# Delta-attention stage: the gated MLP half of each item moved half a round later on all engines

### Which function is being tuned?

```python
x = input_embeds.transpose(1, 0, 2)            # T=256, B=4, D=128 in the stand-alone form; 4 x 512 rows here
for l in range(2):
    h = rmsnorm(x, norm1_w[l])
    x = x + delta_attn(h, Wq[l], Wk[l], Wv[l], Wb[l], Wo[l], onorm_w[l])   # scan over 4 steps, 8 heads of 16
    h = rmsnorm(x, norm2_w[l])
    gy = h @ Wg[l]                              # 128 -> 2 x 352
    g, y = jnp.split(gy, 2, axis=-1)
    x = x + jax.nn.silu(g) * y @ Wd[l]          # 352 -> 128
x = rmsnorm(x, final_norm_w)
# inside delta_attn, per step: pred = S k; S += beta k (v - pred); o = S q; then rmsnorm(o) @ Wo
```

### What does the change do?

It reorders the lists of the four engines and leaves the arithmetic as it is. Scaling the rows by the second norm, turning them and copying the columns, which stood at the end of round r-1 for an item, stand at the head of the next round. The three gated blocks stand behind them, in the second half of the round. `down` is the last piece of TensorE's round, and the add of its result to U goes from the end of VectorE's round to the next round, behind the head factors. The copy of the normed output's columns moves ahead of the first norm's squares on ScalarE; GpSimd computes the factors of the first norm between two pieces of `outputs`. The orders that count the semaphores (TURNS, ADDS) follow.

```diff
-        TURNS = [z for r in ROUNDS for z in (("h", r + 1), ("o", r - 1), ("x", r - 1)) if item(z[1])]
+        TURNS = [z for r in ROUNDS for z in (("x", r - 2), ("h", r + 1), ("o", r - 1)) if item(z[1])]
...
-        ADDS = [z for r in ROUNDS for z in (("out", r - 1), ("mlp", r - 2)) if item(z[1])]
+        ADDS = [z for r in ROUNDS for z in (("mlp", r - 3), ("out", r - 1)) if item(z[1])]
...
             for r in ROUNDS:
                 if item(r):
                     sum_squares(r)
-                if item(r - 2):
-                    gated(r - 2, 0)
                 if item(r - 1):
                     sum_outputs(r - 1)
                 if item(r) or item(r - 1):
                     head_factors(r)
+                if item(r - 3):
+                    nc.vector.wait_ge(D5["wd_done"], r - 2)
+                    add_psum(r - 3, 2)
                 if item(r):
                     query_coefs(r)
+                if item(r - 1):
+                    scale_outputs(r - 1)
+                if item(r):
+                    key_factors(r)
                     key_coefs(r)
                     solve(r, 0)
-                if item(r - 2):
-                    gated(r - 2, 1)
-                if item(r):
-                    solve(r, 1)
                 if item(r - 1):
                     nc.vector.wait_ge(D5["wo_done"], r)
                     add_psum(r - 1, 1)
                 if item(r):
+                    solve(r, 1)
+                if item(r - 2):
+                    gated(r - 2, 0)
+                if item(r):
                     solve(r, 2)
                 if item(r - 2):
-                    gated(r - 2, 2)
+                    gated(r - 2, 1)
                 if item(r):
                     late_outputs(r)
                 if item(r - 3, LAST):
                     finish(r - 3)
                 if item(r - 2):
-                    nc.vector.wait_ge(D5["wd_done"], r - 1)
-                    add_psum(r - 2, 2)
+                    gated(r - 2, 2)
...
                 if item(r - 1):
                     square_outputs(r - 1)
                 if item(r - 2):
-                    silu(r - 2, 0)
+                    scale_rows("x", r - 2, D5["xh2_ready"])
+                    copy_cols(h2T, "x", r - 2, "r2w")
+                if item(r + 1):
+                    copy_cols(hT, "h", r + 1, "r1w")
+                if item(r - 1):
+                    copy_cols(oT, "o", r - 1, "onorm")
                 if item(r + 1):
                     nc.scalar.wait_ge(D5["u_ready"], rows_at(r + 1))
-                    copy_cols(hT, "h", r + 1, "r1w")
                     squares("h", r + 1)
-                if item(r - 2):
-                    silu(r - 2, 1)
...
+                if item(r - 2):
+                    silu(r - 2, 0)
+                    silu(r - 2, 1)
                 if item(r + 1):
                     project(r + 1)
                 if item(r - 1):
-                    copy_cols(oT, "o", r - 1, "onorm")
+                    nc.scalar.wait_ge(D5["u_ready"], u_at("out", r - 1))
+                    squares("x", r - 1)
                 if item(r - 2):
                     silu(r - 2, 2)
-                if item(r - 1):
-                    nc.scalar.wait_ge(D5["u_ready"], u_at("out", r - 1))
-                    squares("x", r - 1)
-                    scale_rows("x", r - 1, D5["xh2_ready"])
-                    copy_cols(h2T, "x", r - 1, "r2w")
...
                 plink(nc.gpsimd.tensor_tensor(o, spread(n, KQ_AT[0], C), u[:, 0:1].to_broadcast([P, C, H, DK]), ALU.mult))
+                if item(n + 1):
+                    factors("h", n + 1)
+                if item(n - 3, LAST):
+                    factors("f", n - 3)
                 nc.gpsimd.wait_ge(D5["step_ready"], (C - 1) * n + 1)
...
                 if item(r - 2):
-                    gated(r - 2, 0)
+                    turn("x", r - 2)
                 if item(r + 1):
                     turn("h", r + 1)
-                if item(r - 2):
-                    gated(r - 2, 1)
-                if item(r + 1):
-                    project(r + 1)
                 if item(r - 1):
                     turn("o", r - 1)
                 if item(r - 2):
-                    gated(r - 2, 2)
+                    gated(r - 2, 0)
...
                 if item(r - 2):
+                    gated(r - 2, 1)
+                if item(r + 1):
+                    project(r + 1)
+                if item(r - 2):
+                    gated(r - 2, 2)
                     down(r - 2)
-                if item(r - 1):
-                    turn("x", r - 1)
```

More of the change, by code:

```diff
@@ L1295, in head_factors, with scale_outputs, key_factors @@
                                                    op1=ALU.mult).then_inc(D5["h_ready"], 1)
[L1296 to L1302, removed]
+            def scale_outputs(m):
+                o = hk(XH5[:, :, m % JT, :])
+                nc.vector.tensor_tensor(o, o, ro.unsqueeze(3).to_broadcast([P, C, H, DK]), ALU.mult
+                                        ).then_inc(D5["o_ready"], 1)
+            def key_factors(n):
+                nc.vector.wait_ge(D5["h_ready"], 2 * n + 1)
+                nc.vector.tensor_tensor(gkf, hkf, rk, ALU.mult).then_inc(D5["h_ready"], 1)
             def query_coefs(n):
@@ L1533, in delta_pool @@
                     query_products(r)
-                if item(r + 1):
-                    factors("h", r + 1)
-                if item(r):
                     weighted_values(r)
-                if item(r - 3, LAST):
-                    factors("f", r - 3)
-                if item(r):
                     outputs(r)
+                else:
+                    if item(r + 1):
+                        factors("h", r + 1)
+                    if item(r - 3, LAST):
+                        factors("f", r - 3)
                 if item(r - 1):
```

### Where does the old version spend its time?

One profiled execution on the slowest core, in us unless ns is written; L12 is line 12 of the kernel. 1 busy time (PEld: TensorE's weight loads), 2 busy tenths in 40 slices (PEclk: granted clock), 3 DMA queues, 4 the chain that ended last, 5 costly groups with the idle time before them and its releaser, 6 DMA issues.

```text
span 907.8 us, 11056 instructions
## 1 busy us (share of the span) xinstructions
PE 608.4 (67%) x3404; PEld 484.9 (53%) x3404; DVE 562.5 (62%) x1435; ACT 347.2 (38%) x957; POOL 366.1 (40%) x442
## 2 busy tenths in 40 slices
PE   4187776178882777760599995366565656479997
PEld 4176775045671767660477882134444434257787
DVE  5655443848977454437798144966767784499712
ACT  1044443043530344431375514354444433256640
POOL 3167776442550677765400013444434431360000
PEclk9999999558785899995799997677878778789999
DMA  7821111200044111114103000000000000100301
GB/s 208 247 66 51 47 47 49 86 1 0 27 146 129 42 48 50 48 46 154 31 1 94 1 1 0 1 0 0 1 0 1 0 0 1 47 1 1 93 1 47
DMA packets 41104, 41.12 MB, mean 45 GB/s; under 512 B 5108, under 2 KB 30230, under 8 KB 41046
## 3 DMA queue, kind: packets, MB, share of 16 engines
q1 hardware_dynamic: 36054, 30.19, 11.0%
q0 software_dynamic: 4992, 10.23, 3.7%
HBM read 30.05 MB, written 10.35 MB: 45 GB/s over the span
## 4 chain that ended last, share of the span: by engine, by line
DVE 33%; PE 30%; POOL 18%; issue 8%; DMA 6%; ACT 5%; SPq 0%; DVEq 0%; POOLq 0%; ACTq 0%
POOL expert_outs L481 7%; POOL arena L477 7%; DMA arena<-expert_rows,arena 4%; PE bank L1596 4%; DVE nmax L955 4%; PE bank L1154 3%; PE bank L1125 3%; PE bank L1140 3%; PE bank L1105 2%; DVE XH L282 2%; DVE arena L1313 2%; PE bank L494 2%; DVE arena L1331 2%; DVE arena L1354 1%; PE bank L552 1%
## 5 line engine op out<-in xcount | busy, mean ns | idle before, releaser
L462 ACT ACTIVATE arena<-bank,arena 128x128 f32<-128x128 f32 x312 | 88.9, 368 | 162.6 <-PE bank L552 162.6
L477 POOL DMA_INDIRECT arena<-expert_rows,arena x78 | 82.7, 1061 | 75.5 <-DVE arena L384 52.4
L396 DVE COPY arena<-arena 128x1156 f32 x78 | 61.7, 791 | 64.0 <-DVE arena L408 53.0
L481 POOL DMA_INDIRECT expert_outs<-arena x78 | 85.7, 1099 | 35.8 <-issue 22.3
L552 PE MATMUL bank<-arena 128*128 128x128 f32 x624 | 86.7, 284 | 1.1 <-DVE arena L396 0.9
L561 PE MATMUL bank<-arena 128*128 128x128 f32 x624 | 83.1, 277 | 0.0
L552 PEld LDWEIGHTS bank<-arena 128*128 128x128 f32 x624 | 79.0, 198 | 1.7 <-DVE arena L396 1.7
L561 PEld LDWEIGHTS bank<-arena 128*128 128x128 f32 x624 | 77.0, 195 | 0.0
L256 POOL TENSOR_SCALAR rs<-mv 128x4 f32<-128x4 f32 x28 | 6.6, 237 | 166.6 <-DVE mv L240 166.6
L1596 PE MATMUL bank<-wd,arena 128*128 128x128 f32 (+1 forms) x192 | 36.9, 376 | 43.2 <-DVE arena L1354 43.2
L544 PE MATMUL bank<-ident,arena 128*128 128x128 f32 x78 | 26.0, 333 | 56.8 <-DMA arena<-expert_rows,arena 54.6
(11 more groups left out here) (289 smaller groups left out, 1554.2 us busy)
## 6 DMA issues: line engine op xcount, KB each, us to landing
arena<-in_L_ffn_w_dram SPq DMA_DIRECT2D x56, 256.0 KB, 4.5
expert_rows<-XH SPq DMA_DIRECT2D x16, 256.0 KB, 5.1
arena<-expert_outs SPq DMA_DIRECT2D x8, 512.0 KB, 6.8
arena<-expert_rows,arena POOLq DMA_INDIRECT x78, 2.6
expert_outs<-arena POOLq DMA_INDIRECT x78, 2.3
X<-in_L_attn_x_dram SPq DMA_DIRECT2D x4, 256.0 KB, 3.4
arena<-in_L_ffn_b_dram SPq DMA_DIRECT2D x16, 64.0 KB, 5.0
wraw<-in_L_ffn_w_dram SPq DMA_DIRECT2D x4, 256.0 KB, 7.7
```

What stands on the lines that cost most here:

```text
L396: nc.vector.tensor_copy(wcur[:, j % 3, :], experts[:, bass.ds(e, 1), :].squeeze(1)).then_inc(S["w_ready"], 1)
L462: nc.scalar.activation(hf[:, j % 2, m * P:(m + 1) * P], bank[j % 2][:, m * P:(m + 1) * P], ACT.Gelu, bias=wcur[:, j % 3, 2 * CH + m:2 * CH ...
L477: nc.gpsimd.indirect_dma_start(xg[:, j % 4, :], None, xrows[k], rows_of(j, rows_in)).then_inc(S[f"got{j % 4}"], 16)
L481: nc.gpsimd.indirect_dma_start(yrows[k], rows_of(j, rows_i), yo[:, j % 4, :], None).then_inc(S[f"put{j % 4}"], 16)
```

### What were the times without the change?

| | before |
|---|---|
| median of 3 runs | 910.05 us (909.73 to 910.39) |
| the profiled execution: time, span in the trace | 909.56 us, 907.8 us |
| TensorE matmul, busy | 608.4 us (67%) |
| VectorE, busy | 562.5 us (62%) |
| ScalarE, busy | 347.2 us (38%) |
| GpSimd, busy | 366.1 us (40%) |
| mean granted TensorE clock, share of full | 0.861 |

### What happened to the run time?

Run time went down by 0.79%.

| | before | after |
|---|---|---|
| median | 910.05 us (907.54 to 913.83, 5 runs) | 902.63 us (902.04 to 903.93, 5 runs) |
| ratio | 1 | 0.9921, 95% interval 0.9898 to 0.9943 |
| span in the trace | 907.8 us | 900.9 us |
| mean granted TensorE clock | 0.861 | 0.852 |

A forecast was written before the change was run, and what follows sets the result against it. VectorE with its hand-over waits was taken to bound the delta stage. Gains of 8 us (round 2), 13 (rounds 3 to 6), 4 (round 7) and 0 to 2 (last rounds) made about 26 us: 884 us, 873 to 898 with 8 chances in 10.

The forecast's parts named there:

- Both lie on the path that sets the end: VectorE in round 3: waits of 4.26 us for the Wd product and 2.08 us for the first silu both set the end.
- About 21.7 us a round: Rounds 3 to 6: length after the change, closed by a new chain from scaled outputs to last silu and product.
- The turn of the outputs, first gated block and output product: Chain behind the scaled outputs in a round: these three pieces take 3.9 us together.
- The scaled outputs: Start of the new chain: outputs are scaled about 8 us into the round.
- The terms behind: Second gated block and silu 2.6 us, projection and squares 4.6, second norm's squares 1.3, last silu and product 1.3.
- the lower clock as the way to the other side: TensorE's gated product takes 2.08 us, not 1.12; round about 26 us, time near 914 us; slower given 0.06.
- The gain for rounds 3 to 6: Each of these rounds gives back 3.3 us, 13 us together.
- The last rounds stay serial: 0 to 2: The last rounds, from round 8 to the end, gain only 0 to 2 us.
- Round 2 and round 7: Round 2, 30.00 us long with a norm awaited at its head, gains about 8 us; round 7, without projection, about 4.

### Why was the prediction wrong?

The main cause of the measured outcome: the first gated product no longer stands at the head of VectorE's round, where VectorE had waited 2.0 to 2.4 us for a silu (6.44 us in round 2), and the rest of the reordering gave most of that gain back. The move alone, on the kernel before, took the time from 910 to 884.57 us (ratio 0.9724, 0.9700 to 0.9748) and made the stage 24.0 us shorter. The change as a whole took 902.63 us, with a stage 8.8 us shorter. Two things account for most of the difference. In the change TensorE stands idle ahead of work that then runs at its lower clock level, and in the last rounds an order on VectorE makes the chain longer; with idle products added on TensorE and the two pieces of that order exchanged, the stage came to 204.2 us, which is 13.4 of the 15.2 us between the change and the move alone. The move was tried only on the kernel before; that it is also what gains in the change is argued, not shown. The direction was forecast rightly, the size was not.

- **"Both lie on the path that sets the end", of VectorE's two long waits (for the Wd product and for the first silu): half wrong.** With the add of the Wd product alone moved to the next round the kernel took 910.92 us (ratio 1.0008, 0.9985 to 1.0031): its wait of up to 4.26 us was beside the path, because Wd product, turn, copy, first gated block and silu made the chain that VectorE then met at its next wait. The silu's wait was the one that mattered. Once it is gone, as with the first gated product moved alone, the add's wait is the only long one left in round 3 (4.26 us); whether it then lies on the path was not tried.
- **"About 21.7 us a round": the mechanism held, one term was mis-sized.** Rounds 4 to 6 took 23.8 to 23.9 us. The turn of the outputs, first gated block and output product were put at 3.9 us; in round 4 they took 5.6 (651.53 to 657.16 us), since a gated product took 1.92 us and not 1.02. The scaled outputs were put about 8 us into the round and were done at 9.2; three small VectorE instructions that took 0.53 us before took 1.93 there, beside GpSimd's products. The terms behind (2.4, 4.4, 1.2 and 1.2 us) were as forecast or a little shorter. With idle products that kept TensorE at work in the gaps the time fell to 892.7 us, and the rounds in which a gated product took 1.02 us took 21.56 us. That this is just the forecast total is in part luck: the outputs were still scaled 1.2 us later than counted, and turn, block and output product then took 3.3 us, less than the 3.9 counted. The forecast had named the lower clock as the way to the other side, with a round of 26 us, but had counted the new chain's products at the higher level; only this one part of the chain ran at the lower. The gain for rounds 3 to 6 was also added up from round 3 (24.9 us): the four took 25.4 us on average before, so 21.7 us a round would have given 14.7 us and not 13. They gave 6.6.
- **"The last rounds stay serial: 0 to 2" us of gain: wrong, and the largest single error; the forecast gave no working for it.** They lost 6.9 us (34.4 to 41.3 us from round 8 to the end). The change put the final norm of one item ahead of the last gated product of another on VectorE. The Wd product waits for that product, and after 3.10 us of idleness on TensorE it takes 5.49 us, where it took 2.94 before, with the next item's turn behind it. With only these two pieces exchanged the kernel took 892.1 us, and this stretch 33.7 us, at a mean granted clock of 0.92 and not 0.81.
- **Round 2 and round 7** were put at 8 and 4 us of gain and gave 5.7 and 2.6. In round 7 the first gated block runs at the lower level (1.91 us a product). Round 2 waits 3.02 us for the last silu, as the later rounds do.

Both repairs together, the two pieces exchanged and the idle products, gave 887.23 us, near the 884 that was forecast for the change. By how much each falls short alone can't be added: the stage shrank by 7.9 and 10.6 us with one edit and by 13.4 with both. Both raise the granted clock of the last rounds (0.92 and 0.87, against 0.81), which is in line with that.

On the clock: a gated product takes 1.02 us at the level of 2.4 GHz and 1.92 us at that of 1.2 GHz: in round 4 of the kernel after the granted clock is 0.50 of full over the first gated block (652.44 to 655.80 us) and 1.00 over the second (from 656.99 us). TensorE had stood still for 2.12 and 0.88 us around one turn before the first. The Trainium skill, "TensorE: Matmul & The Clock Gate", section "Loop structure matters more than you think", says that it is the order of the work which decides whether products run warm; the runs here agree: with the same instructions and only two pieces of VectorE's list exchanged, the granted clock from round 8 to the end was 0.92 and not 0.81.

What stays open: why the change with both repairs is still no faster than the one move alone (887.23 and 884.57 us, ratios 0.9727 and 0.9724, so no difference beyond the noise; stages of 204.2 and 202.4 us). Its rounds 3 to 6 are much alike (21.6 to 23.3 us against 21.7 to 22.7), its last rounds are longer (35.1 against 30.2 us); which piece of the reordering costs that was not tried.

### What carries over to other kernels?

A wait of the busiest engine is on the path only if what it waits for would not be met again at that engine's next wait; move one of two waits alone before both, since here one was worth nothing while the other stood, and the other alone more than three times the whole change. When work is spread over a round, ask which engine now stands idle ahead of its next block, and price TensorE's products behind such a gap at the slow rows. Cost the draining rounds by themselves: pieces that fill a gap in a full round (here a final norm) stand in the way when the rest of the round is gone.

### What did the runs show of the hardware?

Rounds with the same list of instructions ran at different clock levels. With the idle products, the first gated product took 1.91 and 1.92 us in rounds 4 and 6 and 1.02 us in rounds 3 and 5, in alternation, and the rounds 23.2 and 21.6 us. In rounds 4 and 6 the Wd product ahead had taken 2.94 us and left a gap of 2.04 us before the turn; in rounds 3 and 5 it took 4.5 us and left 0.4 us. One reading is that a product that runs fast leaves the longer gap behind it and the next block pays; no run tried it by itself.

VectorE's small instructions grew where GpSimd worked beside them. Timeline of the kernel after, head of round 4: GpSimd's four products of queries and keys, and three of VectorE's head factors.

```profile
642.50 3.32 POOL L1512 TENSOR_TENSOR arena<-arena 128x512 f32<-128x512 f32 x4
...
644.10 0.68 DVE L1285 SCALAR_TENSOR_TENSOR gsm<-gsm 128x32 f32<-128x32 f32 x1
644.70 0.75 DVE L1289 TENSOR_SCALAR gsm<-gsm 128x32 f32<-128x32 f32 x1
645.36 0.50 DVE L1290 TENSOR_SCALAR gsm<-gsm 128x32 f32<-128x32 f32 x1
```

Before, with GpSimd not multiplying at that moment, the three took 0.19, 0.17 and 0.17 us; here 0.68, 0.75 and 0.50, and the last ends at 645.86 as GpSimd's products end at 645.82. The Trainium skill, "SBUF — State Buffer", section "Who interferes with whom", says that VectorE and GpSimd share a pair of ports under an exclusive lock, that a VectorE instruction with two SBUF inputs contends with a GpSimd instruction that reads SBUF, and that in VectorE's 2-port modes, which tensor_scalar can enter, the one that issues first holds the pair for its whole instruction. The trace is in line with it, with 1.4 us in this round. No run took this overlap away by itself, so what it costs in the end is argued only; the kernel before paid a like sum elsewhere in the round (in round 3 the three products for the key coefficients took 1.94 us and a scan step 1.10; in round 4 after, 1.08 and 0.42), and VectorE's busy time in a round is nearly the same, 18.6 and 18.4 us.
